# Routing rows stored in one slot and fetched in the next, and x and v loaded by chunks, in a fused convolution and mixture-of-experts block

### What does this kernel compute?

```
v   = layernorm over channels(x)
xn  = batchnorm(v) * gamma + beta                 # mean and variance over all images and pixels
y   = conv3x3(sign(xn), sign(W)) + b
x   = x + relu(y * box3x3(mean over channels |xn|) * alpha)
t   = tokens of x                                 # one per pixel, 64 values
u   = layernorm(t)
probs = softmax(u @ router.T); the two best of 8 experts, weights normalised -> combine[token, 8]
out = t + u + sum over e of combine[:, e] * (gelu(u @ w1[e] + b1[e]) @ w2[e] + b2[e])
```

### What was edited?

A slot now stores the rows of the slot before and fetches what the slot before had stored. To keep the use of the rows in its place, all of `second_half` and the row sums of the same chunk are in one slot (COMB = WEIGH = 3, PUT 2, GET 1). `stat` gets a second buffer. The fetch is four transfers: experts' pairs m = 0 and 1 for both halves of the partitions, then m = 2 and 3; `weighed(0)` waits for the first two, `weighed(2)` for the others. In SP's slot the fetch comes ahead of the store. x and v are loaded one chunk in each slot, 15 and 25 chunks ahead, with a semaphore each; the seven chunks of v of the first pair are loaded before the end of the first pass's stores. DVE's order is rewritten: `second_half` ends ahead of `first_half(2)`, `gate` comes earlier, `rstd_step(1)` still stands ahead of `weighed(3)`. The order of POOL's and PE's steps is as before. The core of the diff:

```
-COMB = WEIGH - 1
-FETCH = COMB - 1
+COMB = WEIGH
+PUT = COMB - 1
+GET = PUT - 1
+XLOAD, VLOAD = CONV + 4, SIGN + 3
...
-        stat = sb("stat", [128, CH])
+        stat = sb("stat", [128, 2, CH])
...
+            def load_x(p, k):
+                wait(sp, x1_done, 7 * (p.n - 1) + k + 1)
+                passed(sp)
+                sp.dma_start(xin[:, at(k)], x_d[p.n, :, at(k)]).then_inc(x_in[k], 16)
+
+            def load_v(p, k):
+                if p.first():
+                    return
+                wait(sp, sums_ps, 7 * (p.n - 1) + k + 1)
+                passed(sp)
+                sp.dma_start(vt[:, at(k)], v_d[p.n, :, at(k)]).then_inc(v_in[k], 16)
...
+            sp.wait_ge(p_var, 2 * NP)
+            for k in range(NCH):
+                sp.wait_ge(v_stored[k], 16)
+                passed(sp)
+                sp.dma_start(vt[:, at(k)], v_d[0, :, at(k)]).then_inc(v_in[k], 16)
...
-                    on(tau, j, FETCH, put_rows)
-                    on(tau, j, FETCH, get_rows)
...
+                    on(tau, j, GET, get_rows)
+                    on(tau, j, PUT, put_rows)
+                    on(tau, j, XLOAD, load_x)
+                    on(tau, j, VLOAD, load_v)
                     on(tau, j, DONE, store)
                     on(tau, j, SIGN, shift)
...
-                rows_of = c_d[b].rearrange("(e r) n -> e (r n)", e=2)
-                for e2 in range(2):
-                    sp.dma_start(cbc[e2 * C:(e2 + 1) * C, b, :, :, :].rearrange("p m i n -> p (m i n)"),
-                                 rows_of[e2:e2 + 1, :].broadcast_to([C, 2 * EP * CH])).then_inc(c_got[b], 16)
...
+                rows_of = c_d[b].rearrange("(e q r) n -> e q (r n)", e=2, q=2)
+                for q in range(2):
+                    for e2 in range(2):
+                        sp.dma_start(cbc[e2 * C:(e2 + 1) * C, b, 2 * q:2 * q + 2, :, :].rearrange("p m i n -> p (m i n)"),
+                                     rows_of[e2, q:q + 1, :].broadcast_to([C, EP * CH])).then_inc(c_got[b][q], 16)
...
-                if m == 0:
-                    dve.wait_ge(c_got[b], 32 * nth + 32)
+                if m % 2 == 0:
+                    dve.wait_ge(c_got[b][m // 2], 32 * nth + 32)
...
                     on(tau, j, NORM, normed)
-                    second_half(1, 2, 3, 4)
+                    second_half(1, 2, 3, 4, 5, 6)
                     weighed(0)
-                    second_half(5, 6)
+                    second_half(7, 8)
                     weighed(1)
                     if boxed:
                         take_box(tau + BOX_AHEAD)
                     on(tau, j, RSTD, take_variance)
+                    second_half(9)
+                    on(tau, j, RSTD, halve)
                     on(tau, j, MAG - 1, take_magnitude)
-                    on(tau, j, RSTD, halve)
+                    second_half(10)
+                    on(tau, j, RSTD, first_guess)
                     first_half(1)
-                    on(tau, j, RSTD, first_guess)
+                    second_half(11)
                     first_half(2)
-                    second_half(7)
                     on(tau, j, DONE, result)
                     box_step(1)
                     first_half(3)
-                    second_half(8)
+                    box_step(2)
                     first_half(4)
-                    box_step(2)
-                    second_half(9)
+                    on(tau, j, CONV, gate)
+                    box_step(3)
                     first_half(5)
-                    box_step(3)
-                    on(tau, j, CONV, gate)
-                    second_half(10)
+                    weighed(2)
+                    box_step(4)
                     first_half(6)
-                    box_step(4)
-                    weighed(2)
-                    second_half(11)
-                    first_half(7)
                     rstd_step(1)
                     weighed(3)
+                    first_half(7)
                     rstd_step(2)
                     first_half(8)
```

More of the change, by code:

```diff
@@ L292, in metaformer_block @@
         p_x = [[sem(f"p_x{r}{k}") for k in range(NCH)] for r in range(2)]
-        x_a, x_b = sem("x_a"), sem("x_b")
-        v_a, v_b = sem("v_a"), sem("v_b")
+        x_in = [sem(f"x_in{k}") for k in range(NCH)]
+        v_in = [sem(f"v_in{k}") for k in range(NCH)]
         v_stored = [sem(f"v_stored{k}") for k in range(NCH)]
@@ L322, in metaformer_block @@
         c_put = [sem(f"c_put{b}") for b in range(2)]
-        c_got = [sem(f"c_got{b}") for b in range(2)]
+        c_got = [[sem(f"c_got{b}{q}") for q in range(2)] for b in range(2)]
         out_done = sem("out_done")
@@ L390, in _ @@
         def _(sp):
-            def load(dst, src, p, first, done):
+            def load_x(p, k):
+                wait(sp, x1_done, 7 * (p.n - 1) + k + 1)
                 passed(sp)
-                cols = slice(0, first) if done in (x_a, v_a) else slice(first, PIX)
-                sp.dma_start(dst[:, cols], src[p.n, :, cols]).then_inc(done, 16)
+                sp.dma_start(xin[:, at(k)], x_d[p.n, :, at(k)]).then_inc(x_in[k], 16)
[5 more added lines that the diff above has]
+                sp.dma_start(vt[:, at(k)], v_d[p.n, :, at(k)]).then_inc(v_in[k], 16)
             def p1_load(p, k):
@@ L495, in put_rows @@
                 passed(sp)
-                wait(sp, c_got[b], 32 * nth)
+                wait(sp, c_got[b][0], 32 * nth)
                 passed(sp)
-                sp.dma_start(c_d[b], stat[Q_ROW * QUAD:Q_ROW * QUAD + 2 * NE, :]).then_inc(c_put[b], 16)
+                wait(sp, c_got[b][1], 32 * nth)
+                passed(sp)
+                sp.dma_start(c_d[b], stat[Q_ROW * QUAD:Q_ROW * QUAD + 2 * NE, (p.r + k + COMB) % 2, :]).then_inc(c_put[b], 16)
             def get_rows(p, k):
@@ L506, in get_rows @@
                 passed(sp)
-                rows_of = c_d[b].rearrange("(e r) n -> e (r n)", e=2)
-                for e2 in range(2):
-                    sp.dma_start(cbc[e2 * C:(e2 + 1) * C, b, :, :, :].rearrange("p m i n -> p (m i n)"),
-                                 rows_of[e2:e2 + 1, :].broadcast_to([C, 2 * EP * CH])).then_inc(c_got[b], 16)
-            load(vt, v_d, Pair(0, 0), VA * CH, v_a)
-            load(vt, v_d, Pair(0, 0), VA * CH, v_b)
+                rows_of = c_d[b].rearrange("(e q r) n -> e q (r n)", e=2, q=2)
[3 more added lines that the diff above has]
+                                     rows_of[e2, q:q + 1, :].broadcast_to([C, EP * CH])).then_inc(c_got[b][q], 16)
             steps(sp, step)
@@ L656, in turn_sums @@
                     wait(pe, route_a[1], upto(n + ROUTE))
-                to_pixels(misc_b, stat[0:STAT, :]).then_inc(stat_ps, 1)
+                to_pixels(misc_b, stat[0:STAT, (tau.r + j + 1) % 2, :]).then_inc(stat_ps, 1)
             def box_filter(p, n):
@@ L856, in sign @@
             def sign(p, k):
[L858 to L861, removed]
+                act.wait_ge(v_in[k], 16 * p.n + 16)
                 b, nth = (p.r + k) % 2, 7 * p.h + (7 * p.r + k) // 2
@@ L894, in copy_sums @@
                 wait(act, stat_ps, min(n, TOTAL - ROUTE - 1) + MAG if peeled(n) else n + MAG)
-                (c, _), (before, kb) = ahead(tau, j, COMB), ahead(tau, j, FETCH)
+                (c, _), (before, kb) = ahead(tau, j, COMB), ahead(tau, j, COMB - 2)
                 rows = 128 if c.live() else STAT
@@ L899, in copy_sums @@
                     act.wait_ge(c_put[b], 16 * nth + 16)
-                nc.scalar.activation(stat[0:rows, :], sums_bank(n)[0:rows, :CH], ACT.Copy).then_inc(stat_done, 1)
+                nc.scalar.activation(stat[0:rows, (tau.r + j) % 2, :], sums_bank(n)[0:rows, :CH], ACT.Copy).then_inc(stat_done, 1)
             def gap_tanh(p, k):
@@ L1391, in add_x @@
                 g = 7 * p.n + k
[L1392 to L1395, removed]
+                pool.wait_ge(x_in[k], 16 * (p.n + 1))
                 wait(pool, out_done, g - 2 * NCH + 1)
```

### What did one profiled run look like?

One profiled execution on the slowest core, in us unless ns is written; L12 is line 12 of the kernel. 1 busy time (PEld: TensorE's weight loads), 2 busy tenths in 40 slices (PEclk: granted clock), 3 DMA queues, 4 the chain that ended last, 5 costly groups with the idle time before them and its releaser, 6 DMA issues.

```text
span 1939.4 us, 40232 instructions
## 1 busy us (share of the span) xinstructions
PE 1630.3 (84%) x9469; PEld 609.6 (31%) x9469; DVE 1398.5 (72%) x4535; ACT 1047.8 (54%) x1665; POOL 677.3 (35%) x2180
## 2 busy tenths in 40 slices
PE   6999577788888887988798878888788889899886
PEld 2333223333333332333233323333233333333222
DVE  4888816877777776877587777687777777778864
ACT  5666355555555564555465555555455646455443
POOL 2444206433333333433243333333333333334300
PEclk8999768998899998999899998999899999899988
DMA  6888553887877887787788787787778778777776
GB/s 173 257 258 259 177 151 105 190 198 186 206 194 189 201 199 176 182 196 193 176 196 200 188 198 182 197 197 193 184 191 202 196 181 193 184 179 174 171 176 139
DMA packets 120213, 367.89 MB, mean 190 GB/s; under 512 B 23184, under 2 KB 97280, under 8 KB 105632
## 3 DMA queue, kind: packets, MB, share of 16 engines
q1 hardware_dynamic: 118944, 364.59, 74.9%
q10 hardware_dynamic: 1024, 0.61, 0.1%
HBM read 283.92 MB, written 54.59 MB: 175 GB/s over the span
## 4 chain that ended last, share of the span: by engine, by line
DMA 44%; PE 22%; issue 12%; SPq 7%; DVE 6%; POOL 5%; ACT 2%; POOLq 1%; DVEq 0%; ACTq 0%
DMA c_scratch<-stat 23%; DMA cbc<-c_scratch 21%; PE z L757 6%; PE bank L771 5%; SPq L489 3%; DVE hs L1193 2%; PE bank L523 2%; SPq L509 2%; PE bank L768 1%; POOL rtz L1349 1%; POOL rtz L1350 1%; PE bank L684 1%; POOL rtz L1348 1%; PE z L523 1%; PE bank L538 1%
## 5 line engine op out<-in xcount | busy, mean ns | idle before, releaser
L1193 DVE TENSOR_TENSOR hs<-z,cbc 128x896 f32<-128x896 f32 x448 | 486.0, 1086 | 302.8 <-DMA cbc<-c_scratch 280.6
L757 PE MATMUL z<-u,w1s 64*128 64x448 f32 x1792 | 469.6, 630 | 179.0 <-DVE hs L1193 178.5
L920 ACT ACTIVATE z<-z,b1s 128x896 f32<-128x896 f32 x448 | 430.0, 980 | 315.1 <-PE z L757 309.3
L771 PE MATMUL bank<-hs,w2s 128*64 128x448 f32 x1792 | 411.6, 561 | 0.0
L1348 POOL TENSOR_TENSOR rtz<-rt 112x8 f32<-112x8 f32 x336 | 68.0, 202 | 662.8 <-DVE rt L1174 644.9
L757 PEld LDWEIGHTS z<-u,w1s 64*128 64x128 f32 x1792 | 157.3, 201 | 422.8 <-DVE hs L1193 354.7
L900 ACT ACTIVATE stat<-bank 128x448 f32<-128x448 f32 x110 | 59.8, 543 | 226.2 <-PE bank L523 226.2
L1404 POOL TENSOR_TENSOR x1t<-x1t,u 128x448 f32<-128x448 f32 x112 | 127.0, 1134 | 145.9 <-DVE u L1183 145.9
L771 PEld LDWEIGHTS bank<-hs,w2s 128*64 128x64 f32 x1792 | 111.7, 141 | 164.7 <-issue 137.2
L684 PE MATMUL bank<-xs,cw_pass 128*64 128x448 bf16 x1344 | 149.8, 358 | 0.0
L1398 POOL TENSOR_TENSOR x1t<-yr,xin 128x448 f32<-128x448 f32 x112 | 128.1, 1143 | 57.7 <-POOL rt L1351 29.5
(11 more groups left out here) (147 smaller groups left out, 2635.8 us busy)
## 6 DMA issues: line engine op xcount, KB each, us to landing
cbc<-c_scratch SPq DMA_DIRECT2D x224, 896.0 KB, 9.4
xs<-sg SPq DMA_DIRECT2D x448, 58.0 KB, 8.3
v_scratch<-x1t SPq DMA_DIRECT2D x112, 224.0 KB, 3.0
out_dram<-ob SPq DMA_DIRECT2D x112, 224.0 KB, 9.9
vt<-v_scratch SPq DMA_DIRECT2D x16, 896.0 KB, 12.2
xin<-in_x_dram SPq DMA_DIRECT2D x16, 896.0 KB, 12.3
xin<-in_x_dram SPq DMA_DIRECT2D x56, 224.0 KB, 3.6
xs<-in_x_dram SPq DMA_DIRECT2D x56, 224.0 KB, 3.5
```

What stands on the lines that cost most here:

```text
L757: pe.matmul(bank[2 * (m % 2) + i][:, :CH], w1s[rows, m * 128:(m + 1) * 128], u[rows, k, :], start=True, stop=True).then_inc(z_ps, 1)
L771: mm = pe.matmul(rows[i], w2s[:, m, :], hs[:, m, i, :], start=False, stop=(m == EP - 1))
L920: nc.scalar.activation(hidden, hidden, ACT.Gelu, bias=b1s[:, m:m + 1]).then_inc(h_done, 1)
L1193: nc.vector.tensor_tensor(hs[:, m, :, :], z[:, 2 * (m % 2):2 * (m % 2) + 2, 0:CH], cbc[:, b, m, :, :], ALU.mult).then_inc(s_done, 1)
```

### How long did it take before?

| | |
|---|---|
| median of 3 runs | 1940.06 us (1937.63 to 1945.07) |
| the profiled execution | 1941.18 us, of which the span from the first to the last instruction is 1939.4 us |
| PE, DVE, ACT, POOL busy | 84%, 72%, 54%, 35% of the span |
| mean granted TensorE clock | 0.927 |
| DMA | 190 GB/s, the main queue's packets 74.9% of 16 engines' span |

### Faster or slower?

Run time went down by 8.4%.

The changed kernel takes 1777.51 us (median of 4, 1774.77 to 1782.27) against 1939.74 for the kernel before in the same session: a ratio of 0.916, 95% interval 0.9135 to 0.9189. The forecast was 1795, its range 1690 to 1875. The profiled execution took 1777.2 us, of which the span is 1775.4.

A forecast was written before the change was run, and what follows sets the result against it. Bound: DMA waits, DVE idle for cbc while SP stood for the store's landing. 104 slots: 90 x 12.5 + 14 x 13.6 + 4 x 7 = 1343 against 1490.6, -147; filling +5, end -4; 1941 - 146 = 1795 us, range 1690 to 1875.

The forecast's parts named there:

- The separation: Store and fetch in different slots: DVE's wait of 280.6 us for cbc goes, but for the last slots.
- The move that costs: second_half beside copy_parts of the same chunk: DVE's rstd_step(1) waits some 1.4 us a slot for POOL; circle 12.43 us.
- The port lock: POOL's add_u stops holding up step 3 of second_half (0.88 to 0.26), holds up step 3 of first_half at no cost.
- Ordinary slots: The 90 slots with an rstd but no box or iteration start: 12.5 us each, 0.1 of it for hiccups.
- Slots with a box: The 14 slots with the box filter: 12.5 + 0.9 + 0.2 = 13.6 us each.
- Starts of an iteration: The hardware loop's four starts, where everything stands still: some 7 us (6.63) each, unchanged.
- The last eight slots: Slots without rstd at the end, held by the fetch: between 0 and -8 us, taken as -4.
- The filling: Its last three slots, where the same circle through POOL adds some 1.5 us each: +5 us.
- A: Rival: POOL not on the path, DMAs' 11.6 us a slot rule; -257, some 1690 us; chance 0.12.
- B: Rival: SP's queue stays the bound, fetch and store landings; slots 13.3, at most 13.8 us; 1861 us; chance 0.14.
- C: Rival: four smaller transfers each idle the DMA engines at their start; 15.6 us a slot, 2100 us; chance 0.08.
- D: Rival: the fetch comes later by what the store gains, DVE stands at weighed(0) as before; 1930 to 1950; chance 0.04.

The follow-up runs named there:

- the added 0.89 us: Changed kernel written out without the hardware loop, plus one more POOL addition of add_u's size ahead of add_u in each slot: 1816.87 us, ratio 0.939.
- the unrolled run: Changed kernel with the second pass written out, without the hardware loop: 1714.97 us, ratio 0.889.
- the quarter fetch: Changed kernel with add_u behind rstd and weighed(3) ahead of rstd_step(1), only the first quarter of each fetched row transferred: 1744.33 us, ratio 0.904.
- the last experiment: Changed kernel without the hardware loop, add_u ahead of copy_parts on POOL, step 7 of first_half ahead of rstd_step(1) on DVE: 1682.50 us, ratio 0.868.
- three kernels: Changed kernel with POOL's add_u behind rstd, with DVE's weighed(3) ahead of rstd_step(1), or with both: 1768.24, 1769.41 and 1759.02 us.

### Why was the prediction right, point by point?

**The separation.** "So the wait of 280.6 us goes": 10.9 is left, and the run with store and fetch in one slot shows that this, not the order or the loads, is the gain. Right, and tested.

**The move that costs.** Forecast: a wait for POOL of some 1.4 us a slot in the line of `rstd_step(1)`, over 100 us in all. Measured: 1.25 us, 140.1 in all. The circle term by term, forecast and then the rows above:

| | forecast | measured |
|---|---|---|
| weighed(0) to the variance | 2.40 | 2.36 |
| to the end of step 11 | 1.06 | 0.95 |
| to the copy, copy to `add_u` | 0.45 | 0.47 |
| `add_u` to `rstd` | 1.07 | 1.10 |
| `rstd`, and to `rstd_step(1)` | 3.36 | 3.43 |
| to `normed` | 2.08 | 1.89 |
| to step 3 of `second_half` | 1.05 | 1.04 |
| step 3 | 0.26 | 0.26 |
| steps 4 to 6, to weighed(0) | 0.70 | 0.60 |
| the circle | 12.43 | 12.10 |

That this circle sets the slot is shown by the added 0.89 us that came back as 0.90, and by PE's 1.1 us that came back as nothing.

**The port lock.** Forecast: `add_u` leaves step 3 of `second_half` and holds up step 3 of `first_half`, where it costs nothing. Lines 1252 and 1224 have 225 and 908 ns: right. What I did not draw from it is that each of POOL's two additions must hold up something wherever it stands. That cost the experiments more than the prediction.

**Ordinary slots.** 12.5 forecast, hiccups included; 12.51 in the mean of 86. The agreement is in part luck: the 30 unrolled ones take 12.11, below the 12.3 to 12.7 given as a sign, the 56 in the loop 12.73. I had taken one length for both, though the loop's own cost is 0.6 us a slot, as the unrolled run shows.

**Slots with a box.** 13.6 forecast for 14 of them; the 14 take 13.92 in the mean, and here too the forecast lies between two kinds: 13.1 to 13.4 unrolled, 14.22 in the mean of those in the loop.

**Starts of an iteration.** "Some 7 us (6.63); that stays" is the first term that was mis-sized. They take 16.11 us in the mean, 3.4 more than a usual loop slot. One of them, DVE and then PE in the changed kernel, as in the earlier trace rows:

```profile
708.78 0.20 DVE L1145 TENSOR_TENSOR cs<-rl,cs 112x8 bf16<-112x8 f32 x1
712.59 0.62 DVE L1182 TENSOR_TENSOR u<-bank,xc 128x448 f32<-128x448 f32 x1 [3.61 <-issue]
```

```profile
710.58 0.58 PE L540 MATMUL bank<-ct,spread 128*64 128x448 bf16 x2 [4.66 <-issue]
```

DVE stands for 3.61 us and waits for nothing that the profile shows, where before it stood 6.63 for PE. PE's own stop is 4.66 us here, and it begins at 705.92, three microseconds before DVE's last step ends at 708.98; its result is there at 711.16, ahead of DVE's next step. So PE's stop now lies beside DVE's work. Why PE reaches the end of its iteration earlier was not tried by itself; two transfers, old loads and less PE work left these slots at 15.7 to 17.3 us, and with store and fetch in one slot they were 17.4 to 21.9. That much stays open. The term was worth 4 x 3.5 = 14 us.

**The last eight slots.** -4 forecast, -14.6 measured: from weighed(0) of slot 104 to the end of the span it is 81.6 us, before 1939.4 - 1843.2 = 96.2. This is the second term that was mis-sized. Four of these slots take 8.8 to 9.7 us, where all took 11.5 or more before; only the last four have DVE standing over a microsecond ahead of weighed(0), 1.1 to 4.9 us each (three of them for `cbc`, the last put down to "issue"), where all eight did before, 1.5 to 7.7, each time for `cbc`. I had taken the middle of 0 to -8 there, as if the fetch held them all as before. That the fetch holds the end is shown by the quarter fetch, which shortened it by another 13 us.

**The filling.** +5 forecast, weighed(0) of chunk 0 came at 358.4 in place of 352.6: +5.8. The forecast had 1.5 us more in each of the last three slots of the filling; from `rstd_step(1)` to `rstd_step(1)` these take 10.1 to 10.2 us where 8.1 to 8.4 stood, some 1.9 more.

The sum: 104 slots -155.2 (forecast -147), filling +5.8 (+5), end -14.6 (-4), together -164.0 in the span, from 1939.4 to 1775.4, where I had -146. All three differences have a row.

**The rivals.** A (DMA bound at 11.6): wrong for this kernel, the wait for POOL is there. B: wrong at 12.1; at 11.5, in the last experiment, the queue costs DVE its first waits, 4.8 us in 104 slots. C: four transfers cost nothing against two (0.916 and 0.922). With it goes the estimate of 2500 us by the Trainium skill, SBUF — State Buffer, sections "Can I just issue two DMAs to hit both halves?" and "The DMA setup-cost knee (why "@ 1 MiB" ≠ asymptote)", which has the 2 us: a fixed time for each transfer may be there, but it is not exposed where transfers are queued; the DMA engines were busy for 0.88 to 0.91 of the time in the first two windows. D: wrong.

### What carries over to other kernels?

A wait that ends last shows what the next bound will be only after the rewritten order has been walked through as a circle, with starts from the trace, over every engine in it, the order of a helper engine (POOL) above all: here a 280 us wait was traded for one of 140, and the sum said so before. When such a circle is shortened, ask for each operation moved which engine it will hold up at its new place; three kernels that should have saved 50 to 100 us saved 20 at the most by that. And price a hardware loop by a written-out copy: it was worth more than any reordering.

### What did the runs show of the hardware beyond the prediction?

- A hardware loop cost 0.6 us in a slot of some 12 and 3.4 us at each start of an iteration (ordinary slots 12.73 against 12.12, the four starts 16.1 against 12.2). In a loop slot the time is spread over DVE's steps: from `rstd_step(1)` to weighed(3) it is 0.17 us where it is 0.08 written out, from weighed(3) to `normed` 1.97 where it is 1.81.
- Small DVE steps on 8 values a partition, 0.16 to 0.18 us alone, took 1.10 and 1.11 us beside a POOL addition of 1.13 to 1.20; a cast with one input was held up like an operation with two.
- With 10 of 12 matmuls of the convolution left out the time did not fall (0.924 against 0.916), and PE's mean granted clock was 0.953 where the changed kernel had 0.963.
